# First two chunks of phase two loaded during the last unit of phase one, and a reordered start of phase two

### Which function is being tuned?

```python
xn = x * rsqrt(mean(x*x) + EPS) * norm_w
xi, z = split(xn @ in_proj_w.T)
# per direction: xc = silu(causal_conv(xi)); dt, Bm, Cm = xc @ xproj_w.T
# delta = softplus(dt @ dtproj_w.T + dtproj_b)
# h = exp(delta*A) * h + (delta*xc)*Bm ; y = sum_n(h*Cm) + D*xc ; y = y*silu(z)
y = 0.5 * y_f + 0.5 * y_b
x = layernorm(x + x + y @ out_proj_w.T)            # _layernorm(x + attn(x))
probs = softmax(x @ gate_w.T + gate_b); weights, selected = top_k(probs, 2)
# null experts dropped, weights normalised -> combine_w
out = einsum('te,teh->th', combine_w, x @ expert_w + expert_b)
x = layernorm(x + out)
```

### What was edited?

In the last unit SyncE issues, at steps 20, 23, 26, 29, 34 and 37, the loads of y, z and x of chunks 0 and 1, and at step 48 that of the output weights. They go to views of phase-one buffers that phase two then uses as its own `y`, `z`, `xr` and `w_out`; `ident` is also shared. SyncE leaves the first block without a wait for the stores of y and z; it waits for them in phase two, ahead of the load of chunk 2. In phase two the SiLU of chunk 1 comes right behind that of chunk 0, VectorE gates chunk 1 ahead of the router weights of chunk 0, and TensorE does three of the four pair products of chunk 0's first tile ahead of the projection of chunk 1. No arithmetic changes.

```diff
+CHUNK_LOAD_AT = (20, 23, 26, 29, 34, 37)
+W_OUT_AT = 48
...
+        ident = kept("ident", [P, P])
+        tap_diag = kept("tap_diag", [P, CT, TAPS, P])
+        xb = kept("xb", [P, TT, DM])
+        io = kept("io", [P, CT, T])
+        win = kept("win", [P, 2, CT, T + HALO])
+        xc = kept("xc", [P, 2, CT, TC])
+        ys = kept("ys", [P, TC])
+        y2 = xc[:, 0, :, :].rearrange("p (s h) (w e) -> p s (h w) e", s=2, w=2)
+        z2 = win[:, :, :, 0:T]
+        xr2 = tap_diag[:, :, :, :].rearrange("p (s a) (b k) n -> p s (a b) (k n)", s=2, b=2)
+        w_out2 = xb[:, :, :]
...
+                def load_chunk(part):
+
+                    c, what = divmod(part, 3)
+                    if part == 0:
+                        for m in range(CT):
+                            sp.wait_ge(z_stored[m], 16 * (NCH - 2))
+                        sp.wait_ge(skip_made, CT * (NU - 1))
+                        sp.wait_ge(dx_ready, CT * (NU - 1))
+                        freed(sp, ("conv", NU - 1, 2 * CT - 2))
+                        freed(sp, ("conv", NU - 1, 2 * CT - 1))
+                    if what == 0:
+                        sp.dma_start(y2[:, c, :, :], y_dram[c].rearrange("p (t e) -> p t e", e=DI)).then_inc(in_loaded[c], 16)
+                    if what == 1:
+                        sp.dma_start(z2[:, c, :, :], z_dram[c].rearrange("p (m t) -> p m t", t=T)).then_inc(in_loaded[c], 16)
+                    if what == 2:
+                        sp.dma_start(xr2[:, c, :, :], x_chunk[c, :, :, :]).then_inc(in_loaded[c], 16)
+
+                def load_w_out():
+
+                    full(sp, ("turn", front_of(NU - 1), 1))
+                    sp.dma_start(w_out2, out_w.rearrange("(k p) e -> p k e", p=P)).then_inc(w_out_loaded, 16)
...
+                    if v is None and j in CHUNK_LOAD_AT:
+                        load_chunk(CHUNK_LOAD_AT.index(j))
+                    if v is None and j == W_OUT_AT:
+                        load_w_out()
...
                 store_y(GROUPS - 1)
-                sp.wait_ge(y_stored, 32 * GROUPS)
-                for m in range(CT):
-                    sp.wait_ge(z_stored[m], 16 * NCH)
...
-            load(0, 0)
-            sp.dma_start(w_out[:, :, :], out_w.rearrange("(k p) e -> p k e", p=P)).then_inc(w_loaded, 16)
...
-            load(1, 1)
             for e in range(NE):
                 sp.dma_start(w_exp[:, :, e * DM:(e + 1) * DM], expert_w[e].rearrange("(k p) e -> p k e", p=P)).then_inc(e_loaded, 16)
+            sp.wait_ge(y_stored, 2 * 16 * CT * NCH)
+            for m in range(CT):
+                sp.wait_ge(z_stored[m], 16 * NCH)
             sp.wait_ge(v_ready, 2)
             load(2, 0)
...
             def body(c, slot):
                 more = exists(c, 1)
+                first = isinstance(c, int) and c == 0
+                if first:
+                    pairs(c, slot, 0, range(0, 3))
                 if more:
                     project(c + 1)
-                pairs(c, slot, 0)
+                pairs(c, slot, 0, range(3 if first else 0, EP))
...
-            pe.wait_ge(made, 2)
             turn(0, 0)
-            pe.wait_ge(w_loaded, 16 * 4)
+            pe.wait_ge(w_out_loaded, 16)
             project(0)
             transpose(0, 0)
+            pe.wait_ge(w_loaded, 16 * 3)
             router(0, 0)
             turn(1, 1)
...
             silu(0, 0)
+            silu(1, 1)
+            nc.scalar.preload_act_table_set(EXP_AND_LOG)
             head(0, 0)
-            silu(1, 1)
             run(act, body)
...
             logits(0)
+            gate(1, 1)
+            dve.wait_ge(made, 1)
             for stage in range(4):
                 weights(0, 0, stage)
-            gate(1, 1)
             run(dve, body)
```

More of the change, by code:

```diff
@@ L170, in sem, with kept @@
             return ctx.enter_context(nc.semaphore(name))
+        def kept(name, shape):
+            return ctx.enter_context(nc.sbuf_tensor(name, shape, fp32))
+        ident = kept("ident", [P, P])
[9 more added lines that the diff above has]
+        w_out2 = xb[:, :, :]
+        in_loaded = [sem(f"in2_loaded{k}") for k in (0, 1)]
+        w_out_loaded = sem("w_out_loaded")
+        y_stored = sem("y_stored")
+        z_stored = [sem(f"z_stored{m}") for m in range(CT)]
         with ExitStack() as one:
@@ L177, in pb @@
                 return one.enter_context(nc.psum_tensor(name, shape, fp32))
-            ident = sb("ident", [P, P])
             w_in = sb("w_in", [P, KC, 2 * DI])
@@ L183, in mamba_moe @@
             taps = sb("taps", [P, 2, CT, TAPS])
-            tap_diag = sb("tap_diag", [P, CT, TAPS, P])
             skip = sb("skip", [P, 2, CT])
@@ L194, in mamba_moe @@
             series_b = sb("series_b", [P, 1])
-            xb = sb("xb", [P, TT, DM])
             sq = sb("sq", [P, 2, TT])
@@ L199, in mamba_moe @@
             xnT = sb("xnT", [P, KC, T])
-            io = sb("io", [P, CT, T])
-            win = sb("win", [P, 2, CT, T + HALO])
-            xc = sb("xc", [P, 2, CT, TC])
             rows = sb("rows", [64, TC])
@@ L213, in mamba_moe @@
             carry = sb("carry", [P, CT, NS])
-            ys = sb("ys", [P, TC])
             y_fwd = sb("y_fwd", [P, TC])
@@ L246, in mamba_moe @@
             xi_stored = [sem(f"xi_stored{m}") for m in range(CT)]
-            z_stored = [sem(f"z_stored{m}") for m in range(CT)]
             win_loaded = [sem(f"win_loaded{k}") for k in (0, 1)]
@@ L277, in mamba_moe @@
             y_taken = sem("y_taken")
-            y_stored = sem("y_stored")
             fwd_loaded = sem("fwd_loaded")
@@ L1174, in _, with experts @@
                 steps(unit)
-        experts(nc, sem, x_chunk, out_chunk, y_dram, z_dram, out_w, gate_w, gate_b, expert_w, expert_b)
-def experts(nc, sem, x_chunk, out_chunk, y_dram, z_dram, out_w, gate_w, gate_b, expert_w, expert_b):
+        experts(nc, sem, x_chunk, out_chunk, y_dram, z_dram, ident, y2, z2, xr2, w_out2, in_loaded, w_out_loaded, y_stored, z_stored,
+                 gate_w, gate_b, expert_w, expert_b)
+def experts(nc, sem, x_chunk, out_chunk, y_dram, z_dram, ident, y, z, xr, w_out, in_loaded, w_out_loaded, y_stored, z_stored,
+            gate_w, gate_b, expert_w, expert_b):
     fp32 = mybir.dt.float32
@@ L1203, in pb @@
             return two.enter_context(nc.psum_tensor(name, shape, fp32))
-        ident = sb("ident2", [P, P])
-        w_out = sb("w_out", [P, CT, DM])
         w_gate = sb("w_gate", [P, KC, NR])
@@ L1212, in experts @@
         half_power = sb("half_power2", [P, TT])
-        y = sb("y", [P, 2, TT, DI])
-        z = sb("z", [P, 2, CT, T])
         yg = sb("yg", [P, CT, T])
-        xr = sb("xr", [P, 2, TT, DM])
         v = sb("v", [P, 2, TT, DM])
@@ L1240, in experts @@
         made = sem("made2")
-        in_loaded = [sem(f"in2_loaded{k}") for k in (0, 1)]
         e_loaded = sem("e2_loaded")
@@ L1290, in load @@
                 for dst, src in ((y, y_dram), (z, z_dram)):
-                    sp.dma_start(dst[:, slot, :, :].rearrange("p t n -> p (t n)"), src[c, :, :]).then_inc(in_loaded[slot], 16)
+                    sp.dma_start(dst[:, slot, :, :], src[c, :, :].rearrange("p (t n) -> p t n", n=T)).then_inc(in_loaded[slot], 16)
                 sp.dma_start(xr[:, slot, :, :], x_chunk[c, :, :, :]).then_inc(in_loaded[slot], 16)
-            load(0, 0)
-            sp.dma_start(w_out[:, :, :], out_w.rearrange("(k p) e -> p k e", p=P)).then_inc(w_loaded, 16)
             sp.dma_start(w_gate[:, :, :], gate_w.rearrange("(k p) e -> p k e", p=P)).then_inc(w_loaded, 16)
@@ L1328, in body @@
                 root(1, c, EPS)
-            nc.gpsimd.memset(ident[:, :], 0.0).then_inc(made, 1)
             nc.gpsimd.memset(half_power[:, :], -0.5)
             for e in range(NR):
[L1333 to L1336, removed]
+                last = nc.gpsimd.memset(first_key[:, :, e], 16.0 - e)
+            last.then_inc(made, 1)
             root(0, 0, 4 * EPS)
@@ L1460, in silu @@
                 nc.scalar.activation(z[:, slot, :, :], z[:, slot, :, :], ACT.Silu).then_inc(z_ready, 1)
-                nc.scalar.preload_act_table_set(EXP_AND_LOG)
             silu(0, 0)
+            silu(1, 1)
+            nc.scalar.preload_act_table_set(EXP_AND_LOG)
             head(0, 0)
-            silu(1, 1)
             run(act, body)
@@ L1611, in body @@
                 norm(1, c, slot, result)
-            dve.wait_ge(made, 2)
             gate(0, 0)
@@ L1617, in _ @@
             norm(0, 0, 0, v)
-            dve.wait_ge(w_loaded, 16 * 4)
+            dve.wait_ge(w_loaded, 16 * 3)
             logits(0)
+            gate(1, 1)
+            dve.wait_ge(made, 1)
             for stage in range(4):
                 weights(0, 0, stage)
-            gate(1, 1)
             run(dve, body)
```

### What does the profiler show before the change?

The page is one execution under the profiler, slowest core; times in us unless marked ns, Lnnn a source line. Parts: engine busy times, 40 slices in busy tenths (PEclk is TensorE's granted clock), DMA queues, the critical chain, the costliest instruction groups (busy, mean ns, idle before and its releaser), DMA issues. The chain is left out here.

```text
span 4174.9 us, 53023 instructions
## 1 busy us (share of the span) xinstructions
PE 3512.3 (84%) x17024; PEld 2255.9 (54%) x17248; DVE 3720.8 (89%) x3203; ACT 2794.6 (67%) x4986; POOL 3196.2 (77%) x1485
## 2 busy tenths in 40 slices
PE   7888888888888888888888888878787769999998
PEld 3555555555555555555555555555555545555554
DVE  0999999999999999999999999999999966666666
ACT  4787888878887888788878887878787741111110
POOL 1899999999999999999999999999999950000000
PEclk9999999999999999999999999999998889999999
DMA  4566667676667676766676767665666661211110
GB/s 141 189 231 213 225 222 249 224 236 205 238 207 235 221 251 217 239 212 238 213 232 223 250 210 239 213 221 202 233 207 218 202 212 56 91 61 61 70 57 16
DMA packets 346257, 801.61 MB, mean 192 GB/s; under 512 B 32216, under 2 KB 159712, under 8 KB 340736
## 3 DMA queue, kind: packets, MB, share of 16 engines
q1 hardware_dynamic: 345984, 798.34, 56.5%
HBM read 718.54 MB, written 79.69 MB: 191 GB/s over the span
## 5 line engine op out<-in xcount | busy, mean ns | idle before, releaser
L1129 POOL TENSOR_TENSOR c_sb<-state,c_sb 128x1024 f32<-128x1024 f32 x1024 | 2399.6, 2368 | 152.5 <-DVE series L1017 78.9
L616 PEld LDWEIGHTS y_ps<-ident,c_sb 128*128 128x128 f32 x8192 | 1003.1, 148 | 485.5 <-issue 333.6
L870 ACT ACTIVATE decay<-delta,neg_a 128x1024 f32<-128x1024 f32 x896 | 1021.8, 1141 | 282.3 <-DVE state L1048 278.7
L616 PE MATMUL y_ps<-ident,c_sb 128*128 128x128 f32 x8192 | 1136.7, 286 | 60.1 <-POOL c_sb L1129 58.8
L1048 DVE TENSOR_TENSOR_SCAN state<-decay,carry,u_ps 128x1024 f32<-128x1024 f32 x448 | 1042.9, 2342 | 13.3 <-PE u_ps L606 1.3
L1048 DVE TENSOR_TENSOR_SCAN state<-decay,u_ps 128x1024 f32<-128x1024 f32 x448 | 1017.3, 2282 | 18.4 <-PE u_ps L606 6.5
L1026 DVE TENSOR_TENSOR u_ps<-dx,u_ps 128x1024 f32<-128x1024 f32 x672 | 811.8, 1208 | 29.2 <-PE u_ps L578 29.0
L578 PE MATMUL u_ps<-parts,row_sel 128*128 128x512 bf16 x1121 | 397.5, 423 | 236.9 <-DVE state L1048 190.2
L1321 POOL TENSOR_SCALAR rs<-mv 128x4 f32<-128x4 f32 x32 | 7.3, 229 | 719.9 <-DVE mv L1494 719.9
L860 ACT ACTIVATE dxs<-dxT,bT 128x128 f32<-128x128 f32 x1792 | 546.0, 391 | 0.0
L1392 PE MATMUL pE<-w_exp,x1T 128*128 128x512 f32 x1024 | 473.5, 612 | 40.3 <-DVE v L1578 40.3
(11 more groups left out here) (134 smaller groups left out, 3985.6 us busy)
## 6 DMA issues: line engine op xcount, KB each, us to landing
c_sb<-bc_rows SPq DMA_DIRECT2D x1024, 512.0 KB, 5.9
decay<-bc_rows SPq DMA_DIRECT2D x128, 512.0 KB, 3.9
win<-xi_all SPq DMA_DIRECT2D x24, 1030.0 KB, 7.8
xi_all<-io SPq DMA_DIRECT2D x64, 256.0 KB, 3.5
y_half<-ys SPq DMA_DIRECT2D x64, 256.0 KB, 7.6
z_all<-io SPq DMA_DIRECT2D x64, 256.0 KB, 4.8
y_fwd<-y_half SPq DMA_DIRECT2D x64, 256.0 KB, 6.4
y_all<-ys SPq DMA_DIRECT2D x64, 256.0 KB, 7.5
```

The lines of the kernel that those rows point to most:

```text
L616: last = nc.tensor.matmul(y_ps[:, k * P:(k + 1) * P], c_sb[:, r % CRING, k * P:(k + 1) * P], ident[:, :], is_transpose=True, start=(n == 0 ...
L870: nc.scalar.activation(decay[:, s % DECAYS, :], delta[:, g % 2, :], ACT.Exp, scale=neg_a[:, unit_of(u)[2], m, n:n + 1]).then_inc(decay_rea ...
L1129: nc.gpsimd.tensor_tensor(out=c_sb[:, s % CRING, :], in0=state[:, s % RING, :], in1=c_sb[:, s % CRING, :], op=ALU.mult).then_inc(hc_ready, 1)
```

### How long did it take before?

| | |
|---|---|
| time, median of 3 runs | 4176.61 us (4174.23 to 4176.74) |
| the profiled execution's own time | 4176.69 us |
| its span | 4174.9 us |
| TensorE busy | 3512.3 us (84%) |
| VectorE busy | 3720.8 us (89%) |
| ScalarE busy | 2794.6 us (67%) |
| GpSimd busy | 3196.2 us (77%) |
| HBM traffic over the span | 191 GB/s |
| mean granted TensorE clock | 0.932 |

### Faster or slower?

New time over old: 0.9977, so close to no change.

The kernel after the change takes 4165.76 us (median of 13 runs, 4162.67 to 4170.64) against 4175.40 us (median of 13, 4170.7 to 4176.92) for the kernel before: 9.6 us less, a ratio of 0.9977 with a 95% interval of 0.9970 to 0.9985. On another occasion the same two kernels stood at 4165.39 us (8 runs) and 4177.55 us (17 runs), ratio 0.9971 (0.9961 to 0.9982).

What follows compares the result with a forecast made beforehand. The chain that sets the end was taken to run straight through the phase boundary, where all engines stand still. 10.6 + 1.5 - 0.5 - 0.3 = 11.3 us faster, giving 4165.3 us, range 4161.0 to 4169.5.

Steps and rivals of the forecast that it cites:

- 10.6 us from the boundary: Between the phases: nothing waits for y to land, so the first SiLU starts near 3404.8 instead of 3415.43; 10.6 us gained.
- 1.5 us from the order: Phase two's start: pairs done early gain only what TensorE saves on the second projection, about 1 to 3 us; 1.5 taken.
- 0.5 us for a slower first projection: TensorE, phase two: the first projection, now after short transposes and a gap, may take up to 2.5 us more; 0.5 put.
- 0.3 us for the last unit: Phase one's last unit: 5.5 MB more loads, DMA 59.9% busy, c rows six ahead; no loss expected, 0.3 us on average.
- The forecast's way to a slower kernel: Last unit: seven loads each hold up c and b rows for 3 us, 21 us in all, end 4186 us; slower: 0.03.

### Why was the prediction right, and where it was not?

Forecast was 4165.3 us (4161.0 to 4169.5), as 10.6 us from the boundary and 1.5 us from the order, less 0.5 us for a slower first projection and 0.3 us for the last unit. Measured were 4165.76 us. The sum, 11.3 us, stood on a time of before of 4176.61 us (3 runs); against the 4175.40 us of 13 runs, 9.6 us were gained.

**The main cause is the early loading.** At the boundary between the phases, before, the first SiLU of phase two waited until y, z and x of chunk 0 had landed, and no engine had other work: 14.27 us from the last copy of y to that SiLU, and 4.21 us after the change. With the seven loads issued behind the last y stores instead, and all else kept, the kernel took 4172.15 us (ratio to before 0.9993, 0.9983 to 1.0003) and the stretch from the last copy of y to TensorE's third projection 88.8 us instead of 81.6 us (90.6 us before). With the early loads alone, and the wait for the stores of y and z and the old order of phase two back, it took 4165.80 us beside 4177.55 us for the kernel before on the same chip, and 84.4 us for the stretch. So the loads are needed for the gain, and enough for what of it the time can show; in the trace they give 6.3 of the 9.05 us. The Trainium skill has it as a rule ("Issue the DMA early, do compute, wait on its semaphore late", DMA: Bandwidth & Descriptors, Rules for kernel authors); these two runs agree.

**The boundary term was right.** The forecast let the first SiLU start 10.6 us earlier, counted from the end of phase one; it came out at 10.06 us. The difference is the change of blocks itself: I let phase two start when SyncE had issued its last store, and it started 0.65 us later (issue to 3405.61, table load at 3406.26). The table load is now on the path, 1.28 us, as was reckoned. The Trainium skill (ScalarE: Activation LUTs, What ACT_TABLE_LOAD costs) gives about 1283 ns for the load and 1380 ns more for a drain; the trace agrees with the first figure (1.28 us), and the SiLU starts 1.29 us after the load's start, so nothing like the second stands behind it here.

**That nearly all of it would stay won was not so: this term was too small.** I allowed up to 2.5 us for a slower first projection and put 0.5 us into the sum; it cost 2.44 us (9.58 for 7.14 us). The granted clock was 1.00 in the last 5.3 us up to the boundary. There TensorE stood idle for 3.00 us, transposed for 3.2 us with the clock falling to half (mean 0.55), and stood idle for 2.67 us more while ScalarE loaded its table and made the SiLU; the projection had a mean granted clock of 0.74. With twelve more transposes in that last gap the granted clock was 1.00 throughout the projection, which took 7.14 us. The forecast gave as its reason that TensorE had been busy ahead of the old projection. It hadn't been for long: that one too came after 14.42 us of idle and 3.4 us of transposes. But the table load then lay hidden in the wait for data, and the gap was 1.11 us.

So part of the price of the wait came back as clock. With the wait for the stores put back alone, phase two started 2.03 us later, the projection took 8.62 us, and 80 us on only 0.58 us was lost; with the old order in both, the wait cost 0.71 us. A gap alone doesn't settle the length, though. With the seven loads issued behind the last y stores it was 0.88 us, after 12.69 us of idle and 3.7 us of transposes, and the projection still took 8.81 us. And one code doesn't always give one course: in two profiles of the changed kernel the first eight transposes behind the same 3.00 us of idle took 1.46 and 1.06 us, and the projection 9.58 and 9.80 us. That agrees with the Trainium skill (TensorE: Matmul & The Clock Gate, What's actually happening), by which the point of transition moves from run to run with where in the chip's own, free-running count the first matmul lands.

**The order, put at 1.5 us, was about right in size; its reason is shown in part.** With the old order put back alone, the stretch up to the third projection was 2.08 us longer (2.21 us with the wait in both). The forecast said that doing three pairs of expert products early doesn't bring VectorE's adds forward by their own length, but only by what the second projection saves. The second projection did run at full clock (7.07 us, and 10.04 us with the old order) and no longer waited for its gate, and the first add came 2.69 us earlier behind the first projection. The forecast didn't have what followed: TensorE then waits 4.03 us for the first adds, and the matmuls behind that wait are slowed. Pairs, gate, SiLU and table load weren't taken apart. The whole time, 4165.17 us with the old order, doesn't show the 2 us.

**The last unit's loss, put at 0.3 us on average, was also too small.** The forecast took the DMA engines as 59.9% busy in the last unit of phase one and expected no loss from the added loads. A c row is a 512 KB transfer that GpSimd multiplies with a scanned state. GpSimd's waits in the last unit (3192 to 3402 us; line by line: for whom, us, times) after the change:

```profile
  DVE state L1083: 8.0, 8
  DVE series L1052: 3.8, 3
  DMA c_sb<-bc_rows: 1.9, 2
```

In each of the six profiles with early loads GpSimd waited for a c row once or twice, 0.5 to 1.9 us in all, always right behind the loads for chunk 1. In the profile of before and in the one with the loads moved behind the last y stores, never. Between two steps of VectorE on either side of that place the six took 0.50 to 1.90 us longer than before, nearly as much as GpSimd had waited, and the one with the loads moved 0.03 us less. So the early loads hold up a row there, and it delays the scan: a loss of 0.5 to 1.9 us, 1.2 us on the mean of the six. What misled was the average: over the 23 us where it happened the DMA share was 0.85 before and full (1.02) after. The length of the whole unit doesn't show it, since later steps shift by as much for other reasons: 207.1 to 209.1 us with early loads, 208.2 and 205.5 us without. The forecast's way to a slower kernel, held-up rows behind each of the seven loads, 21 us in all, came about at one place and for 1.9 us at most.

**The total was met in part by what the sum didn't hold.** For the boundary the terms come to 11.6 us (10.6 and 1.5, less 0.5); the trace has 9.05 us (90.6 to 81.6 us). The profile after also ran 1.2 us later than before already ahead of the held-up row. At 3192 us, ahead of any early load, five of the six other profiles of changed kernels were 1.3 to 4.3 us late too, and one 0.4 us early; why is open. Against that the part from the third projection on, the same loop over chunks, took 678.6 instead of 683.1 us. That the time landed 0.5 us from the forecast is luck to this extent.

Most of these 4.5 us go by the clock. In every chunk TensorE waits for VectorE at one place, in most chunks by turns about 1.9 and about 4.0 us, and four matmuls stand behind that wait. They take 1.98 us at full clock, and up to 3.8 us otherwise. Two such chunks before:

```profile
3551.60 1.98 PE L1392 MATMUL pE<-w_exp,x1T 128*128 128x512 f32 x4 [1.81 <-DVE v L1578]
...
3598.05 3.78 PE L1392 MATMUL pE<-w_exp,x1T 128*128 128x512 f32 x4 [4.46 <-DVE v L1578]
```

two after, where one fell and one didn't behind the same wait:

```profile
3542.74 3.21 PE L1420 MATMUL pE<-w_exp,x1T 128*128 128x512 f32 x4 [1.87 <-DVE v L1610]
...
3635.96 1.98 PE L1420 MATMUL pE<-w_exp,x1T 128*128 128x512 f32 x4 [1.87 <-DVE v L1610]
```

and one of the kernel with the wait for the stores put back, which didn't fall behind a long wait:

```profile
3774.35 1.98 PE L1423 MATMUL pE<-w_exp,x1T 128*128 128x512 f32 x4 [3.97 <-DVE v L1613]
```

With the short wait and the fast form a chunk takes 43.6 to 43.9 us from projection to projection, with the long wait and the fast form 46.0 us, with a slow form 45.6 to 48.8 us. Over the chunks behind the third projection, in all eight profiles, the four matmuls were slow behind 38 of the 40 waits of about 4 us and behind 7 of the 56 of 1.8 to 1.9 us. Before, 8 chunks are slow and their matmuls take 11.7 us too much together; after, 6 chunks and 8.3 us. That is 3.4 of the 4.5 us. Whether the change itself moves that count is open: the six kernels with early loads have 6 slow chunks each and 676.6 to 678.7 us for this part, the kernel with the loads moved behind the last y stores 8 and 680.4 us, and the single profile of before 8 and 683.1 us.

### What carries over to other kernels?

At a boundary between phases, load the first inputs of the next phase into buffers that the last part of the old one no longer needs; ask first which of them were finished long ago. Price what such a change exposes, not only what it removes: a table load or a clock that was hidden in the wait becomes part of the path. An idle gap ahead of large matmuls can be filled with throw-away ones; here that took 2.79 us off the stretch at the boundary, and the whole time didn't show it. Ask for the load on the transfers where the new ones will be issued and not for its average over a long stretch: at 60% on average it was 85% at that place. Effects of 1 to 3 us in a kernel whose runs scatter by 8 us are read between fixed marks in the trace, not from the time, and what such a stretch shows isn't yet a gain of the whole.

### What did the runs show of the hardware that was not expected?

- TensorE's clock fell to half behind an idle stretch of 3.00 us at the boundary, and behind one wait of 1.87 us in the middle of phase two, while later waits of 1.87 us in the same profile left it at 2.4 GHz, and so did one of 3.97 us in another profile. Behind waits of about 4 us the four matmuls were slow 38 times of 40, behind 1.8 to 1.9 us 7 times of 56. Mean granted clock over the 3.3 us from the start of the matmuls behind the 1.87 us wait, kernel after:

```profile
3542.70:3546.00 3.30, 3.26 (x6) 1.19 (x7) 1.93 (x4) 0.00 (x0) 0.64 (x1) 0.60 0.92 353
```

- Leaving one block and starting the next cost 0.65 us when nothing had to be waited for (last store issued at 3405.61, first instruction of the next phase at 3406.26), and TensorE's idle time there was 3.00 us in all.
- Loads of the first chunks issued behind the y stores needed 10.0 us to the SiLU that waits for them (3403.40 to 3413.43), where the kernel before, with its stores landed, needed 8.85 us (3406.58 to 3415.43). Of the 1.2 us more, 0.7 us were spent issuing the chunk's three loads (done 2.00 us after the first issue for 1.30 us). That the stores still under way are the reason for the rest was not tested by itself.
- Added loads that raised the DMA share of the last unit from 59.9% to 66.6% held up one c row by up to 1.6 us, where the share was full for 23 us, and the scan lost nearly what GpSimd waited. VectorE's step of 128x1024 that starts while GpSimd's product of 128x1024 runs ended 1.07 to 1.09 us behind that product's end in all eight profiles, and took 1.45 to 3.37 us, as it started earlier or later against that end. Why is not shown.
